# An expert stage on one core: three weight-splitting steps moved one place earlier on two engines

## The chip, the cores and the metric

The kernel runs on one core of one Trainium2 chip. The metric is the device time of one launch in microseconds, the median of several runs. A profile of one execution says where the time goes. PE is TensorE (matmuls), DVE is VectorE, ACT is ScalarE, POOL is GpSimd, SP is SyncE, which issues DMAs.

## The reference, cut to what matters

An image tower: an edge filter, a class token, an attention layer without softmax, and a mixture of experts, each added to its input. The change lies in the mixture alone. Cut to that (T is 8224 tokens, C is 256, E is 32 experts, cap is 321 tokens for each):

```python
score = jnp.where(routed, probs, -jnp.inf)
idx = jnp.argsort(-score, axis=0)[:cap].T
xe = xf[idx]
up = jnp.einsum('eci,eji->ecj', xe, w_up)
gate, upv = jnp.split(up, 2, axis=-1)
hact = jax.nn.silu(gate) * upv
ye = jnp.einsum('ecj,eoj->eco', hact, w_down)
out = jnp.zeros((T, C), xf.dtype).at[idx.reshape(-1)].add((w[..., None] * ye).reshape(-1, C))
...
aup = jnp.einsum('tc,gjc->tgj', xf, a_up)
ag, av = jnp.split(aup, 2, axis=-1)
ah = jax.nn.silu(ag) * av
ay = jnp.einsum('tgj,goj->tgo', ah, a_down)
out = out + jnp.einsum('tg,tgo->to', gw, ay)
```

Each of 32 experts takes its 321 tokens, multiplies them by an up matrix of 1024 columns (512 gate, 512 value), forms silu(gate) times value, multiplies by a down matrix and adds the weighted rows to the output. A small adapter per group of two experts runs on the same tokens and is treated as one more chunk of the hidden width.

## The kernel before, in words

The program first computes the edges, the attention layer and the routing; at about 930 us of the span the expert stage begins, in which the 32 experts run one after another. All of the change is there.

**One expert.** An expert n has five chunks of 128 hidden columns (chunk 4 is the adapter). For each chunk TensorE forms gate and value for 322 token columns in PSUM (`up`, L2105, tile ps_s, two buffers). ScalarE takes silu of the gate half (`gate`, L2187, tile sg). VectorE multiplies it by the value half (`hidden`, L2266, tile hm) and splits the result (`hidden_lo`, L2279, tile hs). When all five chunks are there, TensorE forms the down product for three groups of tokens (`down`, L2133, tile ps_av), ScalarE scales the rows (`weigh`, L2213, tile ye), and POOL adds them to the output in DRAM by an indirect DMA (the scatter, L2377).

**High and low parts.** Every operand is used as a high part and a remainder, and a product is three matmuls (`mm3`, L247 to L249). So the weights that a DMA lands in `raw` have to be split: ScalarE copies a piece into `whi` (`split_up`, L2193, and `split_down`, L2203), then VectorE subtracts that from `raw` and writes `wlo` (`split_lo`, L2288, called by `up_lo` and `down_lo`). The up weights of an expert (2560 columns) have four pieces of 640 columns, the down weights (1280 columns) two. The weights of experts 0 and 1 are split at the stage's start, those of experts 2 to 31 while the expert before them runs.

**Tokens.** POOL gathers an expert's token rows by three indirect DMAs (`gather`, L2354, L2361, tile xe), TensorE transposes them (`turn`, L2155, tile ps_f), ScalarE and VectorE split the result (`turned_hi`, L2225, and `turned_lo`, L2304, tile xet). `row_weight` (L2294) forms the rows' factors.

**The order.** Each engine runs its own list, written out by hand in its `body(n, r)`, where n is the expert and r its buffer. TensorE in one body: up 0 and 1 of n; down 0 of n-1; up 2 of n; down 1 of n-1; the transposes for n+1; up 3 of n; down 2 of n-1; up 4 of n. ScalarE and VectorE split up pieces for n+1 and down pieces for n between their other steps; their lists are the ones that the change touches. POOL's loop for an expert issues the three gathers for the expert two further on, then waits for the earlier scatters and issues three scatters as `weigh` delivers rows.

**What waits for what.** The first chunk of an expert waits for all four of its up pieces, for xet and for hidden 3 of the expert before. The first down product waits for hidden_lo 4 and both down pieces. On SP, the up load of expert n+3 waits until the last up piece of expert n+1 has been subtracted, since it lands in the same `raw` buffer, and the down load of n+1 waits in the same way for the last down piece of n-1:

```python
wait(sp, w_lo_up, UPP * (m - 1))
sp.dma_start(raw[r][:, 0:WDN], wexp[bass.ds(m, 1), :, 0:WDN].rearrange("o p w -> (o p) w")).then_inc(up_load[r], 16)
```

POOL's gathers for an expert wait for the transposes and the `row_weight` of the expert two before it, whose buffer they write, and they stand in POOL's list behind the third scatter of the expert three before it.

Of the kernel before, what the change touches and what calls it, by code (L numbers as in the profile page):

```python
# [116 lines left out]
def build(nc, x, cls_rows, w1, b1uv, b1qk, w2, b2, gb, taps, r1w, r1s, r1m, r1b, r2w, wexp, consts, out,  # L117
# [9 lines left out]
    with ctx:  # L127
# [2057 lines left out]
        @block.scalar  # L2185
        def _(act):
            def gate(n, r, j):  # L2187
                act.wait_ge(up_ps, 5 * n + j + 1)
                wait(act, h_done, 5 * n + j - 1)
                b = (5 * r + j) % 2  # L2190
                nc.scalar.activation(sg[b][:, :], ps_s[b][:, 0, :, :].rearrange("p k q -> p (k q)")[:, 0:CW], ACT.Silu).then_inc(gate_act, 1)  # L2191

            def split_up(m, r, k, first=False):  # L2193

                if not there(m) or isinstance(m, int) and m < 2 and not first:
                    return
                if k == 0:
                    act.wait_ge(up_load[r], load_count(m, r, 16))
                    wait(act, up_ps, 5 * (m - 1))
                lo, hi = up_piece[k]  # L2200
                nc.scalar.activation(whi[r][:, lo:hi], raw[r][:, lo:hi], ACT.Copy).then_inc(w_hi_up, 1)  # L2201

            def split_down(m, r, k):  # L2203

                if not there(m):
                    return
                if k == 0:
                    act.wait_ge(down_load[r], load_count(m, r, 16))
                    wait(act, down_ps, ST * (m - 1))
                lo, hi = dn_piece[k]  # L2210
                nc.scalar.activation(whi[r][:, lo:hi], raw[r][:, lo:hi], ACT.Copy).then_inc(w_hi_dn, 1)

            def weigh(m, r, st):  # L2213

                if not there(m):
                    return
                if st == 0:
                    act.wait_ge(w_ready, m + 1)
                    wait(act, added, 16 * ST * (m - 1))
                w = slot_tiles[st][1]  # L2220
                act.wait_ge(down_ps, ST * m + st + 1)
                nc.scalar.activation(ye[r][0:w, st, :], ps_av[(ST * r + st) % 2][0:w, 0:D], ACT.Copy,  # L2222
                                     scale=weight[r][0:w, st:st + 1]).then_inc(ye_done, 1)

            def turned_hi(m, r):  # L2225
                if not there(m):
                    return
                wait(act, up_ps, 5 * (m - 1))
                for kt in range(2):
                    act.wait_ge(xet_ps, 2 * m + kt + 1)  # L2230
                    nc.scalar.activation(xet[r][:, 0, kt, :], ps_f[kt][:, 0:CW], ACT.Copy).then_inc(xet_hi, 1)

            def body(n, r):
                if isinstance(n, int) and n == -1:
                    for m in range(2):
                        for k in range(UPP):
                            split_up(m, m, k, True)
                    nc.scalar.activation(sg[0][0:1, 0:1], cst[0:1, 0:1], ACT.Silu)
                    turned_hi(0, 0)
                    return  # L2240
                if there(n):
                    gate(n, r, 0)
                split_up(n + 1, 1 - r, 0)
                if there(n):
                    gate(n, r, 1)
                split_up(n + 1, 1 - r, 1)
                weigh(n - 1, 1 - r, 0)
                split_down(n, r, 0)
                if there(n):
                    gate(n, r, 2)  # L2250
                split_up(n + 1, 1 - r, 2)
                weigh(n - 1, 1 - r, 1)
                turned_hi(n + 1, 1 - r)
                if there(n):
                    gate(n, r, 3)
                split_up(n + 1, 1 - r, 3)
                weigh(n - 1, 1 - r, 2)
                split_down(n, r, 1)
                if there(n):
                    gate(n, r, 4)  # L2260

            expert_steps(act, body)

        @block.vector
        def _(dve):
            def hidden(n, r, j):  # L2266
                if not there(n):
                    return
                b = (5 * r + j) % 2
                dve.wait_ge(gate_act, 5 * n + j + 1)  # L2270
                wait(dve, down_ps, ST * (n - 1))
                o = ps_s[b][:, 1, :, :].rearrange("p k q -> p (k q)")[:, 0:CW]
                wait(dve, h_lo, 5 * n + j - 1)
                if j < 4:
                    nc.vector.tensor_tensor(hm[b][:, :], o, sg[b][:, :], ALU.mult).then_inc(h_done, 1)  # L2275
                else:
                    nc.vector.scalar_tensor_tensor(hm[b][:, :], o, 0.05, sg[b][:, :], ALU.mult, ALU.mult).then_inc(h_done, 1)

            def hidden_lo(n, r, j):  # L2279
                if not there(n):  # L2280
                    return
                b = (5 * r + j) % 2
                dve.wait_ge(h_done, 5 * n + j + 1)
                nc.vector.tensor_copy(hs[r][:, 0, j, :], hm[b][:, :]).then_inc(h_hi, 1)
                dve.wait_ge(h_hi, 5 * n + j + 1)
                nc.vector.tensor_tensor(hs[r][:, 1, j, :], hm[b][:, :], hs[r][:, 0, j, :].bitcast(f32), ALU.subtract).then_inc(h_lo, 1)

            def split_lo(piece, done, ready, count, r):  # L2288

                lo, hi = piece  # L2290
                dve.wait_ge(ready, count)
                nc.vector.tensor_tensor(wlo[r][:, lo:hi], raw[r][:, lo:hi], whi[r][:, lo:hi].bitcast(f32), ALU.subtract).then_inc(done, 1)  # L2292

            def row_weight(m, r):  # L2294

                dve.wait_ge(xe_load[r], load_count(m, r, 16 * ST))
                wait(dve, ye_done, ST * (m - 1))
                mine = cst[:, CIO + m:CIO + m + 1] if isinstance(m, int) else cst[:, bass.ds(m + CIO, 1)]
                nc.vector.scalar_tensor_tensor(is0[r][:, :], xe[r][:, :, D + 2], mine, xe[r][:, :, D], ALU.is_equal, ALU.mult)  # L2299
                nc.vector.scalar_tensor_tensor(wd[r][:, :], xe[r][:, :, D + 2], mine, xe[r][:, :, D + 1], ALU.not_equal, ALU.mult).then_inc(w_part, 1)  # L2300
                dve.wait_ge(w_part, m + 1)
                nc.vector.tensor_tensor(weight[r][:, :], is0[r][:, :], wd[r][:, :], ALU.add).then_inc(w_ready, 1)

            def turned_lo(m, r):  # L2304
                if not there(m):
                    return
                for kt in range(2):
                    dve.wait_ge(xet_hi, 2 * m + kt + 1)
                    last = nc.vector.tensor_tensor(xet[r][:, 1, kt, :], ps_f[kt][:, 0:CW], xet[r][:, 0, kt, :].bitcast(f32), ALU.subtract)
                last.then_inc(xet_done, 1)  # L2310

            def up_lo(m, r, k, first=False):
                if there(m) and (first or not isinstance(m, int) or m >= 2):
                    split_lo(up_piece[k], w_lo_up, w_hi_up, UPP * m + k + 1, r)

            def down_lo(m, r, k):
                if there(m):
                    split_lo(dn_piece[k], w_lo_dn, w_hi_dn, DNP * m + k + 1, r)

            def body(n, r):  # L2320
                if isinstance(n, int) and n == -1:
                    for m in range(2):
                        for k in range(UPP):
                            up_lo(m, m, k, True)
                    turned_lo(0, 0)
                    row_weight(0, 0)
                    return
                hidden(n, r, 0)
                hidden_lo(n, r, 0)
                hidden(n, r, 1)  # L2330
                up_lo(n + 1, 1 - r, 0)
                hidden_lo(n, r, 1)
                up_lo(n + 1, 1 - r, 1)
                hidden(n, r, 2)
                down_lo(n, r, 0)
                hidden_lo(n, r, 2)
                turned_lo(n + 1, 1 - r)
                hidden(n, r, 3)
                up_lo(n + 1, 1 - r, 2)
                hidden_lo(n, r, 3)  # L2340
                if there(n + 1):
                    row_weight(n + 1, 1 - r)
                up_lo(n + 1, 1 - r, 3)
                down_lo(n, r, 1)
                hidden(n, r, 4)
                hidden_lo(n, r, 4)

            expert_steps(dve, body)
# [85 lines left out]
```

## Time and profile before

| what | value |
|---|---|
| device time, median of 3 runs | 1456.93 us (1456.52 to 1457.65) |
| profiled execution, span from first to last instruction | 1455.2 us |
| TensorE busy | 1270.3 us (87%) |
| VectorE busy | 1212.8 us (83%) |
| ScalarE busy | 893.5 us (61%) |
| POOL busy | 482.9 us (33%) |

The profiled execution's own time is told as its span; the runs' times, taken without a profile, stand 1.3 to 2.5 us above it. A busy TensorE is not TensorE at its peak, since the ends of pipelined matmuls are modelled. Line numbers such as L2292 are those of the kernel file.

### The profile page before, as it was taken

How to read it: one execution, taken by the hardware profiler on the slowest of the kernel's cores; microseconds unless marked ns; L12 is line 12 of the kernel's file. 1: busy time of each engine (PE TensorE's matmuls, PEld its weight loads, DVE VectorE, ACT ScalarE, POOL GpSimd, SP SyncE). 2: the span in 40 equal slices, each digit the busy share in tenths (PEclk: the TensorE clock that was granted, in tenths of full speed). 3: DMA queues.
4: the chain of work that ended last, by engine and by line, in shares of the span. 5: the costliest groups of instructions: out<-in, count | busy, mean ns of one | idle time of the engine just before them, and what ended most of it. 6: DMA issues, size and time to landing. Idle time of an engine off the chain costs nothing. (4 is left out here: it accounts for less than half of the span.)

```text
span 1455.2 us, 33105 instructions
## 1 busy us (share of the span) xinstructions
PE 1270.3 (87%) x11891; PEld 1022.2 (70%) x11891; DVE 1212.8 (83%) x3133; ACT 893.5 (61%) x1608; POOL 482.9 (33%) x457
## 2 busy tenths in 40 slices
PE   4699999999999999999973342499999999999996
PEld 2466666666666666666652232399999999999996
DVE  5689999999999999999879878877777777777773
ACT  1377877887887887887772352545555555555552
POOL 1023233233233233232213000234545555555443
PEclk9799999999999999999996555699999999999998
DMA  8535445445445445442040600155665655655642
GB/s 243 136 93 134 114 115 133 113 115 134 111 117 134 112 116 133 113 116 59 31 145 17 93 0 0 35 178 150 182 176 148 186 172 149 191 166 152 200 120 24
DMA packets 128329, 176.69 MB, mean 121 GB/s; under 512 B 19962, under 2 KB 116620, under 8 KB 124108
## 3 DMA queue, kind: packets, MB, share of 16 engines
q1 hardware_dynamic: 110796, 153.80, 35.5%
q0 software_dynamic: 17408, 21.25, 8.9%
q8 instruction: 76, 1.25, 0.4%
q14 instruction: 49, 0.40, 0.1%
HBM read 133.85 MB, written 41.15 MB: 120 GB/s over the span
## 5 line engine op out<-in xcount | busy, mean ns | idle before, releaser
L797 ACT ACTIVATE at<-ps_s 128x1024 f32<-128x1024 f32 x256 | 248.4, 1027 | 5.4 <-PE ps_s L533 4.3
L2377 POOL DMA_INDIRECT out_rows<-ye,slot_token x96 | 151.3, 1576 | 228.9 <-ACT ye L2222 210.7
L247 PE MATMUL ps_s<-xet,whi 128*128 128x322 f32 x640 | 205.8, 322 | 11.0 <-DVE wlo L2292 9.5
L249 PE MATMUL ps_s<-xet,whi 128*128 128x322 f32 x640 | 199.1, 311 | 0.0
L248 PE MATMUL ps_s<-xet,wlo 128*128 128x322 f32 x640 | 198.5, 310 | 0.0
L2191 ACT ACTIVATE sg<-ps_s 128x322 f32<-128x322 f32 x160 | 70.7, 442 | 171.4 <-PE ps_s L249 171.4
L2292 DVE TENSOR_TENSOR wlo<-raw,whi 128x640 fp32r<-128x640 f32 x192 | 154.0, 818 | 2.3 <-ACT whi L2201 1.3
L2275 DVE TENSOR_TENSOR hm<-ps_s,sg 128x322 f32<-128x322 f32 x128 | 63.2, 494 | 98.4 <-ACT sg L2191 96.6
L549 PE MATMUL ps_av<-at,uv 128*16 128x257 f32 x2048 | 136.5, 384 | 1.0 <-ACT at L841 0.5
L247 PE MATMUL ps_av<-whi,hs 128*128 128x256 f32 (+1 forms) x480 | 134.5, 280 | 0.6 <-issue 0.3
L247 PEld LDWEIGHTS ps_s<-xet,whi 128*128 128x128 f32 x640 | 121.4, 190 | 19.2 <-issue 15.7
L248 PE MATMUL ps_av<-whi,hs 128*128 128x256 f32 (+1 forms) x480 | 134.5, 280 | 0.0
L249 PE MATMUL ps_av<-wlo,hs 128*128 128x256 f32 (+1 forms) x480 | 134.4, 280 | 0.0
L1533 POOL TENSOR_TENSOR rsa<-vea,n 128x2 f32<-128x2 f32 x32 | 22.5, 703 | 337.2 <-DVE vea L1043 337.2
L249 PEld LDWEIGHTS ps_s<-xet,whi 128*128 128x128 f32 x640 | 121.3, 190 | 0.0
L248 PEld LDWEIGHTS ps_s<-xet,wlo 128*128 128x128 f32 x640 | 121.3, 190 | 0.0
L2361 POOL DMA_INDIRECT xe<-token_rows,slot_token x96 | 103.0, 1072 | 30.2 <-issue 28.7
L533 PEld LDWEIGHTS ps_s<-qd,kd 32*128 32x128 f32 x2048 | 69.5, 184 | 43.8 <-issue 39.9
L2201 ACT ACTIVATE whi<-raw 128x640 fp32r<-128x640 f32 x128 | 92.9, 731 | 11.9 <-PEq L2023 11.9
L533 PE MATMUL ps_s<-qd,kd 32*128 32x256 f32 x2048 | 95.6, 303 | 4.8 <-ACT at L797 2.5
L2222 ACT ACTIVATE ye<-ps_av,weight 128x256 f32<-128x256 f32 (+1 forms) x96 | 45.4, 474 | 72.7 <-PE ps_av L249 71.9
L468 PE MATMUL ps_f<-halo,band 108*32 108x256 f32 x1024 | 71.9, 401 | 14.9 <-DMA halo<-gray_dram 14.9
(393 smaller groups left out, 3561.1 us busy)
## 6 DMA issues: line engine op xcount, KB each, us to landing
raw<-in_wexp SPq DMA_DIRECT2D x32, 1280.0 KB, 6.4
halo<-gray_dram SPq DMA_DIRECT2D x96, 288.0 KB
xb<-in_x SPq DMA_DIRECT2D x64, 384.0 KB, 4.8
raw<-in_wexp SPq DMA_DIRECT2D x32, 640.0 KB, 8.1
gray_dram<-g SPq DMA_DIRECT2D x32, 256.0 KB, 3.4
out_rows<-h SPq DMA_DIRECT2D x64, 128.0 KB, 3.2
token_rows<-xf SPq DMA_DIRECT2D x64, 128.0 KB, 2.3
pre_dram<-pre SPq DMA_DIRECT2D x30, 128.0 KB, 1.7
```

The source lines that it names most:

```text
L247: nc.tensor.matmul(o, lh, rh, start=first, stop=False)
L248: nc.tensor.matmul(o, ll, rh, start=False, stop=False)
L249: return nc.tensor.matmul(o, lh, rl, start=False, stop=last)
L468: last = nc.tensor.matmul(bank(unit)[32 * j:32 * j + 32, 256 * f:256 * f + 256], band[:, f, :], halo[r % 2][:, 4 * hf + j, :], start=True, ...
L533: last = nc.tensor.matmul(ps_s[j // 2][:, j % 2, kt, :], kd[r % 2][row, e, a, kt * 128:kt * 128 + 128], qd[r % 2][row, hl, e, a, :], start ...
L549: last = nc.tensor.matmul(o[32 * j:32 * j + 16, 0:R + 1], uv[r % 2][:, kt, 256 + h * 16:256 + h * 16 + 16], at[:, t, j, kt, 0:R + 1], star ...
L797: nc.scalar.activation(at[:, t, 2 * i:2 * i + 2, :, 0:R].rearrange("p j k q -> p (j k) q"), ps_s[i][:, :, :, :].rearrange("p j k q -> p (j ...
L2191: nc.scalar.activation(sg[b][:, :], ps_s[b][:, 0, :, :].rearrange("p k q -> p (k q)")[:, 0:CW], ACT.Silu).then_inc(gate_act, 1)
L2201: nc.scalar.activation(whi[r][:, lo:hi], raw[r][:, lo:hi], ACT.Copy).then_inc(w_hi_up, 1)
L2292: nc.vector.tensor_tensor(wlo[r][:, lo:hi], raw[r][:, lo:hi], whi[r][:, lo:hi].bitcast(f32), ALU.subtract).then_inc(done, 1)
L2361: nc.gpsimd.indirect_dma_start(out=xe[r][0:w, st, :], out_offset=None, in_=token_rows, in_offset=bass.IndirectOffsetOnAxis(ap=slot_token[0 ...
L2377: nc.gpsimd.indirect_dma_start(out=out, out_offset=bass.IndirectOffsetOnAxis(ap=slot_token[0:w, 3 * m + st:3 * m + st + 1], axis=0), in_=y ...
```

## The change

On ScalarE, up piece 2 of the next expert is converted ahead of gate 2 instead of behind it, and up piece 3 ahead of gate 3. On VectorE, down piece 0 is subtracted ahead of hidden 2; up piece 2 right behind hidden_lo 2, ahead of the subtractions for xet; and up piece 3 ahead of hidden 3, where it stood behind `row_weight`. No step is added or removed, and the lists of TensorE, POOL and SP stay as they are.

```diff
@@ -2246,14 +2246,14 @@
                 split_up(n + 1, 1 - r, 1)
                 weigh(n - 1, 1 - r, 0)
                 split_down(n, r, 0)
+                split_up(n + 1, 1 - r, 2)
                 if there(n):
                     gate(n, r, 2)
-                split_up(n + 1, 1 - r, 2)
                 weigh(n - 1, 1 - r, 1)
                 turned_hi(n + 1, 1 - r)
+                split_up(n + 1, 1 - r, 3)
                 if there(n):
                     gate(n, r, 3)
-                split_up(n + 1, 1 - r, 3)
                 weigh(n - 1, 1 - r, 2)
                 split_down(n, r, 1)
                 if there(n):
@@ -2331,16 +2331,16 @@
                 up_lo(n + 1, 1 - r, 0)
                 hidden_lo(n, r, 1)
                 up_lo(n + 1, 1 - r, 1)
+                down_lo(n, r, 0)
                 hidden(n, r, 2)
-                down_lo(n, r, 0)
                 hidden_lo(n, r, 2)
+                up_lo(n + 1, 1 - r, 2)
                 turned_lo(n + 1, 1 - r)
+                up_lo(n + 1, 1 - r, 3)
                 hidden(n, r, 3)
-                up_lo(n + 1, 1 - r, 2)
                 hidden_lo(n, r, 3)
                 if there(n + 1):
                     row_weight(n + 1, 1 - r)
-                up_lo(n + 1, 1 - r, 3)
                 down_lo(n, r, 1)
                 hidden(n, r, 4)
                 hidden_lo(n, r, 4)
```

## Rows read from the trace of the kernel before

**Rows 1.** The page: span, then busy time, share and count of each engine.

```profile
span 1455.2 us, 33105 instructions
...
PE 1270.3 (87%) x11891; PEld 1022.2 (70%) x11891; DVE 1212.8 (83%) x3133; ACT 893.5 (61%) x1608; POOL 482.9 (33%) x457
```

**Rows 2.** TensorE's waits, 930 to 1456 us: us in total, times, longest.

```profile
PE ps_f L2162 <- DMA xe<-token_rows,slot_token: 13.3, 6, 9.8
PE ps_s L247 <- DVE wlo L2292: 9.5, 30, 0.4
```

**Rows 3.** Timeline of TensorE: start, length in us, what, [idle before, releaser].

```profile
1147.01 0.31 PE L249 MATMUL ps_s<-xet,whi 128*128 128x322 f32 x1
1147.15 0.28 PE L247 MATMUL ps_av<-whi,hs 128*128 128x256 f32 x1
...
1158.13 0.31 PE L248 MATMUL ps_s<-xet,wlo 128*128 128x322 f32 x1
1158.28 0.31 PE L249 MATMUL ps_s<-xet,whi 128*128 128x322 f32 x1
1158.93 0.41 PE L247 MATMUL ps_s<-xet,whi 128*128 128x322 f32 x1 [0.35 <-DVE wlo L2292]
1159.18 0.31 PE L248 MATMUL ps_s<-xet,wlo 128*128 128x322 f32 x1
```

**Rows 4.** Timeline of VectorE in the same expert.

```profile
1151.37 0.49 DVE L2275 TENSOR_TENSOR hm<-ps_s,sg 128x322 f32<-128x322 f32 x1 [0.81 <-ACT sg L2191]
...
1153.51 0.89 DVE L2309 TENSOR_TENSOR xet<-ps_f,xet 128x322 fp32r<-128x322 f32 x2
1155.57 0.49 DVE L2275 TENSOR_TENSOR hm<-ps_s,sg 128x322 f32<-128x322 f32 x1 [1.16 <-ACT sg L2191]
...
1157.96 1.56 DVE L2292 TENSOR_TENSOR wlo<-raw,whi 128x640 fp32r<-128x640 f32 x2
```

**Rows 5.** Timeline of ScalarE in the same expert.

```profile
1149.50 0.73 ACT L2211 ACTIVATE whi<-raw 128x640 fp32r<-128x640 f32 x1
1150.90 0.44 ACT L2191 ACTIVATE sg<-ps_s 128x322 f32<-128x322 f32 x1 [0.67 <-PE ps_s L249]
...
1153.05 0.76 ACT L2231 ACTIVATE xet<-ps_f 128x322 fp32r<-128x322 f32 x2
1155.09 0.44 ACT L2191 ACTIVATE sg<-ps_s 128x322 f32<-128x322 f32 x1 [1.28 <-PE ps_s L249]
```

**Rows 6.** Timelines of POOL and, in the fourth row, TensorE; scatters L2377, gathers L2361.

```profile
1142.23 1.49 POOL L2377 DMA_INDIRECT out_rows<-ye,slot_token  x1 [2.80 <-ACT ye L2222]
...
1146.78 1.02 POOL L2361 DMA_INDIRECT xe<-token_rows,slot_token  x1 [0.31 <-issue]
1150.42 1.65 POOL L2377 DMA_INDIRECT out_rows<-ye,slot_token  x1 [2.62 <-ACT ye L2222]
...
1152.47 0.29 PE L2162 MATMUL ps_f<-cst,xe 128*128 128x128 f32 x1
...
1157.62 1.48 POOL L2377 DMA_INDIRECT out_rows<-ye,slot_token  x1 [2.62 <-ACT ye L2222]
...
1411.72 1.02 POOL L2361 DMA_INDIRECT xe<-token_rows,slot_token  x1 [0.30 <-issue]
...
1443.22 1.58 POOL L2377 DMA_INDIRECT out_rows<-ye,slot_token  x1 [4.60 <-ACT ye L2222]
```

**Rows 7.** The gathered tile xe, window 1143 to 1159 us: issue to landing.

```profile
DMA to landing us min/median/max: 5.6/6.1/6.8
```

**Rows 8.** SP's timeline, the up load's issue; then the page's DMA issues.

```profile
1158.96 0.33 SPq L2089 DMA_DIRECT2D raw<-in_wexp  x1
...
raw<-in_wexp SPq DMA_DIRECT2D x32, 1280.0 KB, 6.4
```

**Rows 9.** Windows: length, busy time of five engines, clock, DMA share, GB/s.

```profile
1144.50:1152.40 7.90, 7.90 (x62) 7.90 (x60) 5.95 (x13) 4.31 (x8) 4.34 (x4) 1.00 0.85 298
1415.20:1417.30 2.10, 2.10 (x19) 2.10 (x18) 1.29 (x3) 1.07 (x2) 1.64 (x1) 1.00 0.00 0
```

## Prediction

> **What bounds the kernel now.** The page comes first: TensorE is busy 87% of a 1455.2 us span [rows 1]. So I asked for TensorE's waits from 930 us, where the expert stage begins, to the end [rows 2]. Two entries matter. The product of an expert's first chunk (ps_s) waits 30 times for a subtraction that writes wlo, 9.5 us in all. There are 30 experts whose weights are split while another expert runs (2 to 31), so this is one wait per expert. The transposes (ps_f) wait six times for gathered token rows, 13.3 us in all; 9.8 us of it is one wait, the one that opens the stage, and 3.5 us are five waits later.
>
> The timeline of TensorE across one boundary shows what such a wait takes [rows 3]. Matmuls of this kind start 0.15 us apart (1158.13 and 1158.28). The next start is at 1158.93, 0.65 us later, and the one after it another 0.25 us on. The wait view gives only 0.35 us because it counts from the modelled end of the last matmul (0.31 us long, 0.15 us apart: 0.16 us too little each time). So a boundary loses 0.65 - 0.15 = 0.50 us, and 0.25 - 0.15 = 0.10 us more in refilling.
>
> What ends the wait is the fourth up piece on VectorE. The pair that starts at 1157.96 is up piece 3 and down piece 1, 1.56 us together, so the first of them ends near 1158.8 [rows 4]. It runs there because of its place in the list, behind hidden 3, hidden_lo 3 and row_weight. VectorE sat idle 0.81 us before hidden 2 and 1.16 us before hidden 3 [rows 4]; ScalarE 0.67 us before gate 2 and 1.28 us before gate 3 [rows 5]. In these four holes the change puts its pieces.
>
> **A second limit lies right behind.** One ring runs through POOL: from an expert's transposes (1152.47) to the third scatter (1157.62), 5.15 us; from a third scatter (1142.23) to the start of the third gather issue (1146.78), 4.55 us; and from there to the next transposes (1152.47), 5.69 us [rows 6]. Together 15.39 us, the distance between the third scatters of two experts (1142.23, 1157.62). A gather of this stretch takes 5.6 us at the least from issue to landing [rows 7], so the third lands at 1152.4, just ahead of the transposes. The gathers are nearly as late as the weights, and 0.6 us taken from TensorE alone would be given back there. For a period of 15.39 - 0.60 = 14.79 us the third gather must land within 14.79 - 9.70 = 5.09 us.
>
> **The change part by part.** *ScalarE.* Split 2 moves ahead of gate 2, split 3 ahead of gate 3; each takes 0.73 us, as down piece 0 does [rows 5]. Down piece 0 starts at 1149.50, so split 2 would end near 1150.96, and gate 2, which started at 1150.90, comes at most 0.06 us later. The two conversions that start at 1153.05 end at 1153.81, split 3 at 1154.54, gate 3 starts at 1155.09 as now. Queued behind the gates are hidden 2 and 3; TensorE needs hidden 2 for chunk 4, which starts after the last down product, and hidden 3 for the next expert's first chunk at 1158.4, over 2 us later. So these edits cost nothing; with that cover gone, 0.06 us per expert.
>
> *VectorE.* Down piece 0 moves ahead of hidden 2. VectorE is free from 1150.56 (1151.37 less 0.81), a piece takes 0.82 us or less (1.56 for two), so hidden 2 would start near 1151.38 instead of 1151.37. Up piece 2 moves ahead of the subtractions for xet (1153.51); what stood between hidden 2 and these is one piece before and one after, so xet comes at most 0.1 us late. Up piece 3 follows xet (0.89 us, to 1154.40) and split 3 (1154.54), and ends near 1155.36; hidden 3 started at 1155.57. No work is added. The last up piece is ready at 1155.4 instead of 1158.8, and the product wants it at 1158.4: the wait goes with 3 us to spare. Late next would be xet, ready at 1154.5, and hidden 3, at 1156.1; neither reaches 1158.4. Passing three waits that are met may cost TensorE's sequencer something that the old wait hid: at most the 0.14 us from the piece's end to the product's start, at least nothing. I take nothing, since the down products pass three waits too and start 0.14 us behind the matmul before them (1147.01, 1147.15) [rows 3].
>
> *SP.* The up load of expert n+3 waits for that last up piece: it was issued at 1158.96, 0.2 us behind it [rows 8], and would now be at about 1155.5. Its 1280 KB land 6.4 us after issue by the median [rows 8], near 1161.9 instead of 1165.4. The down load on the same queue waits for down piece 1, which comes at most one piece (0.8 us) sooner.
>
> *The gathers.* Today they share the DMA engines with both loads, and 298 GB/s move in that stretch [rows 9]. Moved, the up load would be down before the third gather is even issued (1152.47 + 9.70 = 1162.2). The trace holds this case once: for expert 31 no up load is left to issue, its third gather was issued at 1411.72 [rows 6], and from 1415.20 on no byte moves [rows 9]. That bounds the landing at 3.5 us; the other bound is 6.8 us, the slowest beside both loads [rows 7]. I take 3.5, since that row has the same queue, the same issues and the down load beside it. The ring is then 9.70 + 3.5 = 13.2 us, 1.6 us inside 14.79.
>
> *POOL beside VectorE.* Some moved subtractions now stand beside other POOL issues. A first scatter's issue took 1.65 us beside VectorE's work (1150.42) and 1.58 us near the kernel's end (1443.22) [rows 6]; each such meeting thus costs up to 0.07 us, three of them 0.2 us inside a ring with 1.6 us to spare, and I add nothing. The Trainium skill, SBUF — State Buffer, "Who interferes with whom", says that a VectorE instruction with two inputs in SBUF contends with a GpSimd instruction that reads SBUF. Taken at its worst, an estimate, each of three subtractions would hold an issue of the ring for a whole 0.82 us, the ring would be 15.7 us and nothing would be gained; the trace shows contention no larger than 0.07 us.
>
> **The sum.** Boundaries: 9.5 + 30 x 0.16 = 14.3 us of waiting, and 30 x 0.10 = 3.0 us of refill: 17.3 us. Later waits for gathered rows, counted short by the same 0.16: 3.5 + 5 x 0.16 = 4.3 us. Together 21.6 us: the span goes from 1455.2 to 1433.6 us. The median of the runs, 1456.93 us, lies 1.7 us above the span, which I keep: 1435.3 us, the forecast. Measurements here tell about 0.2% (3 us) from no change.
>
> **The rivals.** *The gathers stay late.* If the third still takes 5.7 us, the period stays 15.4 us and TensorE waits at the transposes instead: 1456.5 us. For it: no gather of [rows 7] took less than 5.6 us. Against: expert 31's [rows 9]. Chance 0.09. *Half way*: landings near 5.4 us, or a new wait of 0.3 us at each boundary, leave half of the gain: 1446 us. Chance 0.08.
>
> *Slower.* The up load now meets the third scatter (issued at 1157.62), and the gathers stand behind that scatter in POOL's queue. If this stretches the third gather to 6.8 us, the slowest seen [rows 7], the ring is 16.5 us, 1.1 us over today's; over some 27 experts 30 us: 1487 us. It decides from a landing over 5.7 us. Against: the load is down at 1161.9, ahead of the third gather's issue. Chance 0.06. The Trainium skill, DMA: Bandwidth & Descriptors, "Queues, rings and completion order", says that each engine takes turns between the queues that have work, packet by packet; by that the scatter's rows would each wait behind a weight packet, which is this rival's way. That gathers beside both loads take 5.6 us and more agrees with it. *The boundary is not freed*, because up piece 3 itself waits for the conversions for xet: for that the transposes would have to come over 3 us late, and I count it in the half-way case.
>
> **How the numbers follow.** Forecast 0.77, half way 0.08, gathers late 0.09, slower 0.06. Faster is 0.77 + 0.08 = 0.85, same 0.09, slower 0.06. The forecast's own ends are 1432 us (every gather wait and refill larger by half) and 1440 us (0.14 us for the sequencer at 30 boundaries, 4.2 us, left). The range takes in half way: 1432 to 1447 us, which leaves out 0.15.
>
> **What would show it.** Right: no wait of TensorE for wlo between experts, 14.8 us from one expert to the next, up loads issued some 3 us ahead of an expert's first product, gathers landing within 4.5 us, no wait for xe after the opening. Wrong: ps_f waiting for xe in most experts (gathers late), landings over 6 us (slower), or a boundary gap that another releaser ends (half way).

## The result and the profile after

The changed kernel takes 1435.37 us (median of 4 runs, 1434.56 to 1436.34). The kernel before, run beside it, takes 1456.72 us. The ratio is 0.985, with a 95% interval of 0.9836 to 0.9864: 21.3 us less, where 21.6 us had been worked out.

The page's first lines, and its line of the chain that ended last, by engine; the last row is that line in the kernel before:

```profile
span 1434.6 us, 33105 instructions
...
PE 1265.3 (88%) x11891; PEld 1025.2 (71%) x11891; DVE 1229.4 (86%) x3133; ACT 892.6 (62%) x1608; POOL 492.3 (34%) x457
...
PE 33%; POOL 0%; DMA 0%; issue 0%; ACT 0%; DVE 0%; POOLq 0%; ACTq 0%
...
PE 25%; DVE 3%; DMA 2%; POOL 2%; issue 2%; ACT 1%; DVEq 0%; POOLq 0%; ACTq 0%
```

The small shares of VectorE, DMA and POOL in that chain are gone; almost all that is left of it is TensorE.

TensorE's waits from 930 us to the end, the view of [rows 2]:

```profile
PE ps_f L2162 <- DMA xe<-token_rows,slot_token: 9.8, 1, 9.8
PE ps_s L247 <- DVE xet L2309: 1.1, 1, 1.1
```

The 30 waits for wlo are gone, and of the six waits for gathered rows only the one that opens the stage is left. Across a boundary, where [rows 3] had a hole of 0.65 us, the timeline of TensorE now shows an even beat. The first two rows are the last of one expert, the next two the first of the next:

```profile
1166.08 0.31 PE L248 MATMUL ps_s<-xet,wlo 128*128 128x322 f32 x1
1166.23 0.31 PE L249 MATMUL ps_s<-xet,whi 128*128 128x322 f32 x1
1166.38 0.31 PE L247 MATMUL ps_s<-xet,whi 128*128 128x322 f32 x1
1166.52 0.31 PE L248 MATMUL ps_s<-xet,wlo 128*128 128x322 f32 x1
```

0.15 us lies between the starts at 1166.23 and 1166.38 and 0.14 us behind that: neither a wait nor a refill, and nothing for three waits that are already met. The timeline of VectorE in the expert that ends there, against [rows 4]:

```profile
1157.70 1.55 DVE L2292 TENSOR_TENSOR wlo<-raw,whi 128x640 fp32r<-128x640 f32 x2
1159.33 0.49 DVE L2275 TENSOR_TENSOR hm<-ps_s,sg 128x322 f32<-128x322 f32 x1
...
1160.63 0.82 DVE L2292 TENSOR_TENSOR wlo<-raw,whi 128x640 fp32r<-128x640 f32 x1
1161.47 0.89 DVE L2309 TENSOR_TENSOR xet<-ps_f,xet 128x322 fp32r<-128x322 f32 x2
1162.42 0.83 DVE L2292 TENSOR_TENSOR wlo<-raw,whi 128x640 fp32r<-128x640 f32 x1
1163.51 0.49 DVE L2275 TENSOR_TENSOR hm<-ps_s,sg 128x322 f32<-128x322 f32 x1 [0.26 <-ACT sg L2191]
```

The pair at 1157.70 is up piece 1 and down piece 0, ahead of hidden 2 (1159.33). Up piece 2 stands ahead of xet, up piece 3 ahead of hidden 3. Of the 1.16 us that VectorE used to idle there, 0.26 us is left. Up piece 3 ends at 1163.25 and is wanted at 1166.38: 3.1 us to spare. ScalarE, against [rows 5]:

```profile
1158.09 0.73 ACT L2201 ACTIVATE whi<-raw 128x640 fp32r<-128x640 f32 x1
1158.85 0.44 ACT L2191 ACTIVATE sg<-ps_s 128x322 f32<-128x322 f32 x1
```

Split 2 ends at 1158.82 and gate 2 starts at 1158.85, with no idle time noted: the hole is filled to the brim. POOL, and with it TensorE's transposes (third row) and SP's up load (last row), against [rows 6] and [rows 8]:

```profile
1150.75 1.49 POOL L2377 DMA_INDIRECT out_rows<-ye,slot_token  x1 [2.58 <-ACT ye L2222]
...
1155.30 1.25 POOL L2361 DMA_INDIRECT xe<-token_rows,slot_token  x1 [0.30 <-issue]
...
1160.43 0.27 PE L2162 MATMUL ps_f<-cst,xe 128*128 128x128 f32 x1
...
1165.57 1.50 POOL L2377 DMA_INDIRECT out_rows<-ye,slot_token  x1 [2.60 <-ACT ye L2222]
...
1148.63 0.33 SPq L2089 DMA_DIRECT2D raw<-in_wexp  x1
```

The ring still takes 4.55 us from a third scatter to the third gather (1150.75, 1155.30) and 5.14 us from the transposes to a third scatter (1160.43, 1165.57). The two scatters lie 14.82 us apart; before, 15.39. The up load goes out at 1148.63, 2.9 us ahead of the expert that starts at 1151.55; before, it went out as the expert started. How long the gathers of tile xe take, first in the window of [rows 7] (1143 to 1159 us), then from 1010 to 1390 us, and the page's line of the up load:

```profile
DMA to landing us min/median/max: 3.1/3.7/4.2
...
DMA to landing us min/median/max: 3.1/4.1/4.9
...
raw<-in_wexp SPq DMA_DIRECT2D x32, 1280.0 KB, 7.4
```

These figures take in all three gathers of an expert. The third one issued at 1155.30 took 3.1 us, so it landed 2.0 us ahead of the transposes.

The stage accounts for all of the gain. Expert 2's first product starts at 972.14 us in the trace of before and at 974.08 after. From there to the end of the span are 483.06 and 460.52 us, so the stage is 22.5 us shorter; what lies ahead of it took 1.9 us more in this one execution. Read from start to start on TensorE, the 30 boundaries are 17.3 us shorter, and the 30 groups of transposes, with the two matmuls behind each, 5.7 us: together 23.0 us, within 0.5 us of the whole.

### The profile page after: what moved, and what is told of

Read it like the earlier page. It is cut to its first block and busy times, and to the rows that moved or that the text cites. A ratio compares the mean times of both kernels' runs of the same rounds, so it can differ in the third digit from the quotient of the medians.

```text
span 1434.6 us, 33105 instructions
## 1 busy us (share of the span) xinstructions
PE 1265.3 (88%) x11891; PEld 1025.2 (71%) x11891; DVE 1229.4 (86%) x3133; ACT 892.6 (62%) x1608; POOL 492.3 (34%) x457
## 3 DMA queue, kind: packets, MB, share of 16 engines
q8 instruction: 76, 1.25, 0.4%
## 5 line engine op out<-in xcount | busy, mean ns | idle before, releaser
L2377 POOL DMA_INDIRECT out_rows<-ye,slot_token x96 | 154.5, 1609 | 196.8 <-ACT ye L2222 171.7
L1533 POOL TENSOR_TENSOR rsa<-vea,n 128x2 f32<-128x2 f32 x32 | 22.5, 704 | 338.5 <-DVE vea L1043 338.5
L2361 POOL DMA_INDIRECT xe<-token_rows,slot_token x96 | 109.1, 1137 | 30.1 <-issue 28.7
L1533 POOL TENSOR_TENSOR rsz<-vez,n 128x2 f32<-128x2 f32 x32 | 30.5, 953 | 162.0 <-DVE vez L1043 162.0
```

The source lines that it names most:

```text
L2361: nc.gpsimd.indirect_dma_start(out=xe[r][0:w, st, :], out_offset=None, in_=token_rows, in_offset=bass.IndirectOffsetOnAxis(ap=slot_token[0 ...
L2377: nc.gpsimd.indirect_dma_start(out=out, out_offset=bass.IndirectOffsetOnAxis(ap=slot_token[0:w, 3 * m + st:3 * m + st + 1], axis=0), in_=y ...
```

## The experiments

All times are medians. Each ratio is against the kernel before, run beside it (medians 1454.90 to 1455.43 us); how much less a run takes is worked out from the ratio.

### Is the earlier load needed?

The first run keeps both engines' new lists and holds the up load back to about where it was:

```diff
-                    wait(sp, w_lo_up, UPP * (m - 1))
+                        sp.wait_ge(w_lo_up, UPP)
+                    wait(sp, w_lo_dn, DNP * (m - 2))
...
-                    wait(sp, w_lo_dn, DNP * (m - 1))
...
+                    load_up(n + 2, r)
+                    if isinstance(n, int) and n == NE - 2:
+                        wait(sp, w_lo_dn, DNP * n)
                     load_down(n + 1, 1 - r)
-                load_up(n + 3, 1 - r)
```

The up load of expert n+3 now waits for down piece 1 of expert n, and the down load follows it on the queue.

> The changed lists of ScalarE and VectorE, but SP issues the up load only after down piece 1 of the running expert, some 0.5 us into an expert, as before the change. My theory (the earlier up load is what makes the gathers early enough): TensorE no longer waits for wlo, but waits for xe at the transposes of most experts; gathers take 5.6 us or more again, and the period is 15.3 to 15.9 us: 1450 to 1468 us. Rival (the gain comes from the earlier last piece alone, the gathers had room anyway): no wait for xe, period 14.8 us, 1434 to 1438 us.

1450.65 us, ratio 0.9971 (0.9960 to 0.9982). The waits of TensorE from 960 us on, and the landings of xe from 1010 to 1390 us:

```profile
PE ps_f L2164 <- DMA xe<-token_rows,slot_token: 9.0, 16, 1.4
...
DMA to landing us min/median/max: 5.0/6.0/6.9
```

No wait for wlo is left, yet four fifths of the gain are gone: TensorE waits at the transposes instead, in 16 experts. The freed boundary by itself is given back one step later.

The second run cuts the held load to half its bytes, on top of the first:

```diff
-                    sp.dma_start(raw[r][:, 0:WDN], wexp[bass.ds(m, 1), :, 0:WDN].rearrange("o p w -> (o p) w")).then_inc(up_load[r], 16)
+                    sp.dma_start(raw[r][:, 0:WDN // 2], wexp[bass.ds(m, 1), :, 0:WDN // 2].rearrange("o p w -> (o p) w")).then_inc(up_load[r], 16)
```

> The run with the held up load, with that load also cut to its first half (the second half of the up weights of experts 2 to 31 stays that of expert 0 or 1). If the held load costs time through the gathers that share the engines with it, halving it gives most of it back: no or few waits for xe, 14.8 us an expert, ratio 0.985 to 0.988. Rival (the held run is slow because of SP's other list, the later down load for one): the ratio stays near 0.997.

1433.20 us, ratio 0.9855 (0.9838 to 0.9872), with no wait for xe of TensorE behind the opening. So the first run's loss comes from the load's bytes beside the gathers and not from SP's other list.

The third run makes that cut in the kernel before, to price the gathers' term alone:

> The kernel before, with the up loads of experts 2 to 31 cut to their first half (640 KB instead of 1280 KB); the second half of the up weights stays that of expert 0 or 1. It prices the gathers' term alone. My theory: gathers land at least 1 us sooner, the five later waits for xe go, the waits for wlo stay as they are: 4.3 us off, 1451.5 to 1453.5 us. Rival (those waits come from POOL's own issue times, not from the loads): 1456 to 1457.5 us with the waits for xe still there.

1451.88 us, ratio 0.9976 (0.9967 to 0.9986): 3.5 us less (2.0 to 4.8). TensorE's waits from 960 us on begin with

```profile
PE ps_s L247 <- DVE wlo L2292: 9.5, 30, 0.4
```

and none for xe is among them. The 30 waits at the boundary are exactly those of [rows 2].

### Which step does it?

VectorE's new list with ScalarE's old one, and the reverse (each is one half of the diff above):

> VectorE's new list with ScalarE's old one: up piece 3 is converted behind gate 3, so its subtraction ends some 1.5 us later than in the changed kernel and hidden 3 comes behind it, about 1 us ahead of the next expert's first product; the up load is issued 1.7 us later. My theory: the boundary stays free, gathers take 4.4 to 5.1 us, and nearly the whole gain is kept: 1435 to 1441 us. Rival (both halves are needed: VectorE stands behind ScalarE and hidden 3 comes late): TensorE waits for hm or wlo at the boundary, 0.3 to 0.6 us per expert again, 1445 to 1456 us.

> ScalarE's new list with VectorE's old one. VectorE takes up piece 3 at its old place, whatever ScalarE has ready. My theory: nothing changes, TensorE's 30 waits for wlo (9.5 us) and the later waits for xe stay: within 0.2% of the kernel before. Rival (ScalarE's earlier pieces are part of the gain): 5 us or more off.

| kernel | us | ratio (95% interval) |
|---|---|---|
| VectorE's list only | 1434.11 | 0.9862 (0.9846 to 0.9879) |
| ScalarE's list only | 1454.99 | 1.0003 (0.9994 to 1.0013) |

ScalarE's half alone leaves the 30 waits for wlo at 9.5 us. VectorE's half alone leaves no wait for wlo and none for xe behind the opening; its 1434.11 us lie 0.9 us below the range that I expected, so ScalarE's half adds nothing that can be seen. Then a single line of it, up piece 3 ahead of hidden_lo 3:

```diff
                 up_lo(n + 1, 1 - r, 2)
+                up_lo(n + 1, 1 - r, 3)
                 hidden_lo(n, r, 3)
                 if there(n + 1):
                     row_weight(n + 1, 1 - r)
-                up_lo(n + 1, 1 - r, 3)
```

> The kernel before with one line moved: up piece 3 is subtracted right behind up piece 2, ahead of hidden_lo 3 and row_weight. The piece is ready about 1.2 us sooner than before, some 0.9 us ahead of its need, and the up load is issued 1.2 us sooner. My theory: no wait for wlo, but the gathers are relieved only in part (4.9 to 5.5 us), so that TensorE waits for xe in a part of the experts: 1437 to 1447 us. Rival (only the boundary's wait counts): 1434 to 1437 us, no wait for xe.

1435.64 us, ratio 0.9870 (0.9854 to 0.9887). My own expectation for it fell: I had the gathers late in a part of the experts, 1437 to 1447 us, and the time is the rival's. The waits from 960 us on and the landings:

```profile
PE ps_f L2162 <- DMA xe<-token_rows,slot_token: 1.0, 2, 0.7
...
DMA to landing us min/median/max: 4.1/5.2/6.2
```

The landings show why it is not the rival's reason. They are 0.8 us shorter than those of the held load. The third gathers alone, which the ring is about, take 4.5 us at the median against 5.5 with the held load, and the limit worked out was 5.09: just enough, and two waits are left of the 16. I had mis-sized how much 1.2 us of earlier load is worth to the gathers. The same line with the whole change beside it:

> The changed kernel once more, beside the one-line version on the same chip. My theory: once the third gather lands within 5.1 us the rest is slack, so the whole change and the one line differ by no more than the few experts in which the one line's gathers come late: ratio 0.985 here, at most 0.0015 below the one line's. Rival (every step of the change brings its share): at least 0.003 below it.

> The one-line version again, in the same call as the whole change: ratio 0.985 to 0.987 by my theory; 0.988 or more by the rival that every step of the change brings its share.

| kernel | us | ratio (95% interval) |
|---|---|---|
| the whole change | 1434.63 | 0.9858 (0.9842 to 0.9875) |
| one line | 1435.52 | 0.9867 (0.9851 to 0.9884) |

They differ by 0.0009, inside either interval, as expected; the one line again shows short waits for xe (three, 1.3 us). The whole change shows one here as well:

```profile
PE ps_f L2162 <- DMA xe<-token_rows,slot_token: 0.2, 1, 0.2
```

The other moved steps bring room, hardly any time. No version here is clearly faster than the changed kernel.

### One step later, and what POOL meets there

Up piece 3 ahead of row_weight only, behind hidden_lo 3:

```diff
                 hidden_lo(n, r, 3)
+                up_lo(n + 1, 1 - r, 3)
                 if there(n + 1):
                     row_weight(n + 1, 1 - r)
-                up_lo(n + 1, 1 - r, 3)
```

> The kernel before with up piece 3 ahead of row_weight alone, 0.5 us sooner than before and one step later than in the one-line version. The piece ends about when TensorE wants it, so the boundary's wait is gone or under 0.1 us; the up load goes out 0.7 us later than in the one-line version. My theory: third gathers near 5.2 to 5.5 us, over the 5.1 that the ring allows, so TensorE waits for xe in many experts and the period is 14.9 to 15.2 us: 1438 to 1448 us. Rival (only the boundary's wait counts): 1434 to 1437 us.

1445.34 us, ratio 0.9929 (0.9915 to 0.9942): half of the gain. The time is as expected, the reason only in part. TensorE's waits from 960 us on, the landings, then POOL's third scatter and third gather in one expert, and VectorE beside them:

```profile
PE ps_f L2162 <- DMA xe<-token_rows,slot_token: 4.9, 10, 1.3
...
DMA to landing us min/median/max: 4.5/5.4/6.4
...
1167.50 2.04 POOL L2377 DMA_INDIRECT out_rows<-ye,slot_token  x1 [2.60 <-ACT ye L2222]
...
1172.61 1.02 POOL L2361 DMA_INDIRECT xe<-token_rows,slot_token  x1 [0.30 <-issue]
...
1167.34 0.82 DVE L2292 TENSOR_TENSOR wlo<-raw,whi 128x640 fp32r<-128x640 f32 x1
...
1172.62 0.49 DVE L2275 TENSOR_TENSOR hm<-ps_s,sg 128x322 f32<-128x322 f32 x1 [0.21 <-ACT sg L2191]
1173.03 0.82 DVE L2292 TENSOR_TENSOR wlo<-raw,whi 128x640 fp32r<-128x640 f32 x1
```

The landings are 0.2 us longer than the one line's at the median, and the third gathers alone are as well (4.7 us), too little for ten waits. The rest of these waits is the third scatter: its issue takes 2.04 us instead of 1.48 [rows 6], so the third gather starts 5.11 us behind it (1167.50, 1172.61) and not 4.55. The ring is 0.56 us longer, and its allowance for the landing shrinks from 5.09 to 4.53 us. The issue began while up piece 3 had 0.66 us left to run.

The boundary is not quite free either. The last product of one expert and the first two of the next:

```profile
1168.16 0.31 PE L249 MATMUL ps_s<-xet,whi 128*128 128x322 f32 x1
1168.30 0.40 PE L247 MATMUL ps_s<-xet,whi 128*128 128x322 f32 x1
1168.54 0.31 PE L248 MATMUL ps_s<-xet,wlo 128*128 128x322 f32 x1
```

The first product starts on the beat, 0.14 us behind the last one, and no wait is noted; yet the second follows 0.24 us behind it. That is the refill of [rows 3], and it stands at most boundaries of this run, 2.6 us together. From start to start, the transposes take some 7 us more than in the one line. Both together are about the 9.7 us between the two runs.

In the changed kernel the third gather's issue is stretched as well, 1.25 us at 1155.30 against 1.02 in [rows 6]. The last run moves the piece that stands beside its end:

```diff
-                up_lo(n + 1, 1 - r, 0)
                 hidden_lo(n, r, 1)
+                up_lo(n + 1, 1 - r, 0)
```

> The changed kernel with up piece 0 subtracted behind hidden_lo 1 instead of ahead of it. In the changed kernel the third gather's issue on POOL takes 1.25 us against 1.02 before, and up piece 0 stands beside its end. If that subtraction stretches it, the issue is back at 1.02 us here; if hidden 1 beside its middle does, it stays at 1.25. The time stays within 0.2% of the changed kernel's, 1432 to 1438 us, by either.

1434.29 us, ratio 0.9856 (0.9841 to 0.9871). POOL's third gather and VectorE beside it:

```profile
1153.60 1.25 POOL L2361 DMA_INDIRECT xe<-token_rows,slot_token  x1 [0.30 <-issue]
...
1153.45 0.50 DVE L2286 TENSOR_TENSOR hs<-hm,hs 128x322 fp32r<-128x322 f32 x1
1154.09 0.49 DVE L2275 TENSOR_TENSOR hm<-ps_s,sg 128x322 f32<-128x322 f32 x1
```

The issue still takes 1.25 us, so up piece 0 is not it. Hidden 1 (1154.09) is not it either: in the run above it runs inside a third gather's issue (1172.62 beside 1172.61), and that one takes 1.02 us. What both stretched cases share is a subtraction of two SBUF tiles that is already running when the issue starts: here that of hidden_lo 0 with 0.35 us left, there up piece 3 with 0.66 us left. They add 0.23 and 0.56 us, what is left less 0.1 us. A subtraction that starts during an issue adds nothing (1173.03).

No run moves hidden_lo 0 on purpose, but the changed kernel's own trace has the contrast. From 1010 to 1390 us, 25 of 26 third gathers start with 0.34 to 0.36 us of that subtraction left and take 1.24 to 1.26 us. The other one, the first two rows here, starts with 0.06 us left and takes 1.02 us. The next two rows are a first scatter that starts with 0.77 us of a piece left (the second of the pair) and takes 2.28 us where 1.64 is usual. The last two are from the run one step later: the subtraction is over 0.22 us before a first scatter starts:

```profile
1376.75 0.49 DVE L2286 TENSOR_TENSOR hs<-hm,hs 128x322 fp32r<-128x322 f32 x1
1377.18 1.02 POOL L2361 DMA_INDIRECT xe<-token_rows,slot_token  x1 [0.30 <-issue]
...
1364.77 1.55 DVE L2292 TENSOR_TENSOR wlo<-raw,whi 128x640 fp32r<-128x640 f32 x2
1365.55 2.28 POOL L2377 DMA_INDIRECT out_rows<-ye,slot_token  x1 [1.94 <-DMA out_rows<-ye,slot_token]
...
1144.74 0.82 DVE L2292 TENSOR_TENSOR wlo<-raw,whi 128x640 fp32r<-128x640 f32 x1
1145.78 1.64 POOL L2377 DMA_INDIRECT out_rows<-ye,slot_token  x1 [1.93 <-DMA out_rows<-ye,slot_token]
```

## Why the prediction was right, and where it was not

**The boundary.** Right in place and size. The wait and the refill are gone, the beat is 0.15 us, and a third scatter follows the one before after 14.82 us where 14.79 had been worked out. Read from start to start in both traces, the 30 boundaries give 17.3 us, as worked out. The runs agree: 21.3 us in all less 3.5 us for the gathers (the half load in the kernel before) leaves 17.8 us. The 0.16 us added to each wait for the modelled end, and the 0.10 us of refill, were part of this: the wait view alone gave 9.5 us.

**The gathers as the second limit.** Right, and shown by the held load: with the boundary freed and the load late, 4.2 us of the gain are left, and halving the load's bytes brings the rest back. So the rival in which only the boundary counts falls. The term was worth 3.5 us (2.0 to 4.8) by the half load and 5.7 us from start to start in the traces, where 4.3 had been worked out: the short waits and the refill behind them were left out. That the forecast is met within 0.1 us is thus partly luck: against the larger term stand 1.9 us more ahead of the stage, in the profiled execution.

**The landing.** 3.5 us had been taken from expert 31 for the third gather. The changed kernel's gathers take 3.1 to 4.9 us, 4.1 at the median, so the mark of 4.5 us for all of them was too tight. The third ones alone, of which this trace shows the landing in every second expert, take 3.1 to 4.5 us, 4.0 at the median, and 3.4 in the second trace of the change. There one of them took 5.4 us, over the limit of 5.09, and cost the one wait of 0.2 us.

**The up load.** Its time was mis-sized: 7.4 us from issue to landing by the median, not 6.4. The one issued at 1148.63 took 6.7 us, to 1155.3, just when the third gather's issue starts (1155.30); by the median a load lands 0.7 us later still. So it is not down ahead of that issue, by which the step had ruled out the slower rival. It now runs beside scatters; that fits the rival's way, though no run shows that the scatters are what makes it longer. The third gather still had 2.0 us to spare, so the rival's end was not reached.

**POOL beside VectorE.** This step failed, in its source and in size. From two first scatters (1.65 and 1.58 us) I took that a meeting costs up to 0.07 us. A meeting costs what is left of the subtraction, less about 0.1 us: 0.23 us at the third gather of the changed kernel, 0.56 us in the run one step later. The pair that I read does not show a meeting's price at all: its subtraction had 0.14 us left when the issue began (it began at 1150.42, and VectorE was free at 1150.56), and a first scatter with none running takes 1.64 us too (1145.78 above). What sets these apart from the 1.58 us near the kernel's end stays open. The Trainium skill, SBUF — State Buffer, "Who interferes with whom", on two inputs in SBUF against a GpSimd instruction that reads SBUF, agrees with these runs in sign; my estimate by it at its worst (2.5 us for three meetings) was above what is seen, since one issue per expert on the ring is met. The sum did not suffer, since the third gathers land 1.1 us inside the limit at the median.

**ScalarE's half and the other moves.** Costed at nothing, and they cost nothing; they gain nothing alone either (1.0003). I had not asked whether VectorE's list, or one line of it, would do by itself. It does.

## What to carry to other kernels

When a wait is removed, look for the ring that comes next and ask what the same step triggers: here an earlier subtraction also sent a large load out earlier, and without that the freed time was lost at the next wait. Correct a wait view for pipelined ends by the distance between starts, and add the refill, which can be there even where no wait is noted. For a price that the trace does not show alone, look for the one place where the disturber is missing, as the last expert without an up load.

## What the runs showed of the hardware

An indirect DMA's issue on POOL that begins while VectorE subtracts two SBUF tiles is longer by what is left of that subtraction, less about 0.1 us (0.06 us left: nothing more; 0.35 us left: 0.23 more; 0.66 us left: 0.56 more; 0.77 us left: 0.64 more). One that begins first is not stretched by a subtraction that starts during it (1.02 us), and that subtraction takes its usual 0.82 us. A product of which one input lies in PSUM does not do it: in the one line's trace first gathers that start with 0.46 to 0.48 us of hidden 4 left take 1.10 us, as they do with none left in the kernel before. Which part of the issue is held up is not shown. And one place in a list decided 10 us: piece 3 behind hidden_lo 3 instead of ahead of it takes 1445.34 us instead of 1435.64.
